# Three instead of two of the five probability chunks turned through DRAM, with their splitting moved between engines

### What is the reference?

```python
q = _rope(_rmsnorm(einsum('bsd,ed->bse', x, Wq)), pos)      # k likewise; v without norm
k_all = concatenate([kc, k]); v_all = concatenate([vc, v])  # 640 keys
scores = where(valid, einsum('bqhd,bkhd->bhqk', q, k_all) * SCALE, -1e30)
probs = softmax(scores, axis=-1)
o = einsum('bhqk,bkhd->bqhd', probs, v_all)
x = x + einsum('bse,de->bsd', o, Wo)
```

### Which lines change?

`LATE` goes from 2 to 3, so that two chunks are left to TensorE's transposes. ScalarE makes the high part of the late chunks between the second and third exponential instead of before the first, and scales the last head's probabilities itself. The low part is done by chunks: two on GpSimd, among the scalings of the other heads, and one on VectorE. TensorE multiplies the high parts first and the low parts after them, and does the whole query projection ahead of both. GpSimd rotates the queries before it norms the key; VectorE does the query rope before it splits the attended values, and the sums of squares after. `q_rot` shares the memory of `q_a`.

```diff
-LATE = 2
+LATE = 3
...
+        def late_part(t, k):
+            return late(t).rearrange("p (i c x) -> p i c x", c=LATE, x=QH * PAGE)[:, :, k, :]
...
# GpSimd
-            def late_lo(n):
+            def late_lo(n, k):
                 gp.wait_ge(s_lh, n)
-                gp.tensor_tensor(late(pTl), f32(late(pTl)), f32(late(pTh)), ALU.subtract).then_inc(s_ll, 1)
+                gp.tensor_tensor(late_part(pTl, k), f32(late_part(pTl, k)), f32(late_part(pTh, k)),
+                                 ALU.subtract).then_inc(s_ll, 1)
...
-                if not is_step(n, 1):
-                    late_lo(number(gp, n - 1))
...
-                for h in range(QH):
+                for h in range(QH - 1):
+                    if h == 1 and not is_step(n, 1):
+                        late_lo(number(gp, n - 1), 0)
                     form_wait(gp)
                     gp.wait_ge(s_ri[h], n)
                     gp.tensor_scalar(prob[:, h, :], prob[:, h, :], row_inv[:, h:h + 1], 1.0, ALU.mult,
                                      ALU.mult).then_inc(s_pn, 1)
+                if not is_step(n, 1):
+                    late_lo(number(gp, n - 1), 1)
...
                 keys(n)
+                rotate(n)
                 normed_key(n)
-                rotate(n)
                 values(n, 1 - u)
                 query_scale(n)
...
# ScalarE
+            def last_head(n):
+                h = QH - 1
+                act.wait_ge(s_ri[h], n)
+                act.activation(prob[:, h, :], prob[:, h, :], ACT.Copy, scale=row_inv[:, h:h + 1]).then_inc(s_pna, 1)
...
-                if not is_step(n, 1):
-                    late_hi(number(act, n - 1))
                 for h in range(QH):
+                    if h == 2 and not is_step(n, 1):
+                        late_hi(number(act, n - 1))
                     act.wait_ge(s_s, n * QH - (QH - 1 - h))
                     act.activation(prob[:, h, :], prob[:, h, :], ACT.Exp, bias=neg_max[:, h:h + 1], scale=-1.0,
                                    accum_out=row_sum[:, h:h + 1]).then_inc(s_e, 1)
...
                     project(n, 1 - u)
+                    last_head(n)
+                    square_queries(n)
                     keys(n)
                     attended(n)
                     values(n, 1 - u)
...
-                    square_queries(n)
...
# VectorE
+            def late_lo(n):
+                dve.wait_ge(s_lh, n)
+                lo(late_part(pTl, LATE - 1), f32(late_part(pTl, LATE - 1)), late_part(pTh, LATE - 1)).then_inc(s_lld, 1)
...
             def turn_late(n):
-                dve.wait_ge(s_pn, n * QH)
+                dve.wait_ge(s_pn, n * (QH - 1))
+                dve.wait_ge(s_pna, n)
...
                 inverse(1)
+                if not is_step(n, 1):
+                    late_lo(number(dve, n - 1))
                 inverse(2)
                 inverse(3)
...
                     if first_new_wq(g, b):
                         split_wq(g + 1, 1 - w, (2, 3))
-                    else:
-                        rope_k(n, shifted(b, 1), 1 - u)
+                    rope_k(n, shifted(b, 1), 1 - u)
                     turn_late(n)
+                    rope_q(n, shifted(b, 1))
                     attended(n)
-                    if first_new_wq(g, b):
-                        rope_k(n, shifted(b, 1), 1 - u)
-                    rope_q(n, shifted(b, 1))
+                    square_sums(n)
...
# TensorE
-                    if not first_new_wq(g, b):
-                        next_kv((2, 3))
-                    project_q(next_w, (0, 1), next_xs)
+                    next_kv((2, 3))
+                    project_q(next_w, range(C), next_xs)
                 if not is_step(n, 1):
-                    pe.wait_ge(s_ll, n - 1)
+                    pe.wait_ge(s_lh, n - 1)
                     for c in LATE_CHUNKS:
-                        ins = mm3(ps[:, 6, :], both(v[1 - u], c), late_cols(c), False, c == LATE_CHUNKS[-1])
+                        vh, vl = both(v[1 - u], c)
+                        ph, _ = late_cols(c)
+                        pe.matmul(ps[:, 6, :], vh, ph, start=False, stop=False)
+                        pe.matmul(ps[:, 6, :], vl, ph, start=False, stop=False)
+                    pe.wait_ge(s_lld, n - 1)
+                    pe.wait_ge(s_ll, (n - 1) * (LATE - 1))
+                    for c in LATE_CHUNKS:
+                        vh, _ = both(v[1 - u], c)
+                        _, pl = late_cols(c)
+                        ins = pe.matmul(ps[:, 6, :], vh, pl, start=False, stop=c == LATE_CHUNKS[-1])
                     ins.then_inc(s_pv, 1)
-                if first_new_wq(g, b):
-                    next_kv((2, 3))
-                if not last:
-                    project_q(next_w, (2, 3), next_xs)
```

More of the change, by code:

```diff
@@ L161, in cond_resid_kernel @@
         q_a = at("q_a", 89088, [P, QH, D], F32)
-        q_b = at("q_b", 91136, [P, QH, D], F32)
-        q_rot = at("q_rot", 147456, [P, QH, D], F32)
+        q_b = at("q_b", 147456, [P, QH, D], F32)
         k_a = at("k_a", 121856, [P, D], F32)
@@ L167, in cond_resid_kernel @@
         k_rot = at("k_rot", 68864, [P, D], F32)
-        prob_turned = at("prob_turned", 93184, [P, D // PAGE, LATE, QH, PAGE], F32)
+        prob_turned = at("prob_turned", 91136, [P, D // PAGE, LATE, QH, PAGE], F32)
         qTh, qTl = pair("qT", 97280, 99328, [P, QH * S])
@@ L247, in cond_resid_kernel @@
         s_vnh = sem("v_new_hi")
+        s_pna = sem("last_head_prob_ready")
+        s_lld = sem("late_pT_lo_by_vector")
         s_kms, s_kpow = sem("k_mean_square"), sem("k_rstd_ready")
@@ L644, in rotate @@
                 terms = q_terms0 if is_step(n, 0) else (q_a, q_b)
-                gp.tensor_tensor(q_rot[:], terms[0][:], terms[1][:], ALU.add).then_inc(s_qr, 1)
+                gp.tensor_tensor(terms[0][:], terms[0][:], terms[1][:], ALU.add).then_inc(s_qr, 1)
             def query_scale(n):
@@ L1197, in rope_q @@
                                   ALU.mult).then_inc(s_qab, 1)
-                dve.tensor_reduce(sumsq[:, 0:QH], junk[:, 0:QH, :], mybir.AxisListType.X, ALU.add).then_inc(s_sum, 1)
             def rope_k(n, b, u):
@@ L1217, in turn_late, with square_sums @@
                 ins.then_inc(s_lt, 1)
+            def square_sums(n):
+                dve.tensor_reduce(sumsq[:, 0:QH], junk[:, 0:QH, :], mybir.AxisListType.X, ALU.add).then_inc(s_sum, 1)
             def queries(n):
@@ L1231, in _ @@
             rope_q(0, 0)
+            square_sums(0)
             add_block2(1)
@@ L1526, in turn_queries @@
                 pe.wait_ge(s_qr, n + 1)
+                turned = q_terms0[0] if is_step(n, 0) else q_a
                 for h in range(QH):
-                    ins = pe.transpose(ps[:, 4, cut(h)], q_rot[:, h, :], ident[:])
+                    ins = pe.transpose(ps[:, 4, cut(h)], turned[:, h, :], ident[:])
                 ins.then_inc(s_qtt, 1)
@@ L1620, in turn @@
                     for h in range(QH):
-                        if k == 0:
-                            pe.wait_ge(s_pn, n * QH - (QH - 1 - h))
+                        if k == 0 and h < QH - 1:
+                            pe.wait_ge(s_pn, n * (QH - 1) - (QH - 2 - h))
+                        elif k == 0:
+                            pe.wait_ge(s_pna, n)
                         ins = pe.transpose(ps[:, k % 4, cut(h)], prob[:, h, cut(chunks[k])], ident[:])
```

### What did one profiled run look like?

The page is one execution under the profiler, slowest core; times in us unless marked ns, Lnnn a source line. Parts: engine busy times, 40 slices in busy tenths (PEclk is TensorE's granted clock), DMA queues, the critical chain, the costliest instruction groups (busy, mean ns, idle before and its releaser), DMA issues.

```text
span 1330.1 us, 23926 instructions
## 1 busy us (share of the span) xinstructions
PE 1310.3 (99%) x7240; PEld 1135.2 (85%) x7240; DVE 1000.8 (75%) x2232; ACT 772.3 (58%) x1561; POOL 916.1 (69%) x1097
## 2 busy tenths in 40 slices
PE   8999999999999999999999999999999999999998
PEld 7788877878878888888888888888888888888886
DVE  4644422978878888788888888887888788887876
ACT  4744310466666666666666666666666666655574
POOL 0333143778887778778877887788778877887762
PEclk9999999999999999999999999999999999999999
DMA  8666575345556555655555555566555655545545
GB/s 198 224 234 229 193 263 186 103 128 163 155 159 181 152 164 152 191 158 157 163 167 156 165 172 170 157 164 175 162 160 146 187 157 163 156 137 149 140 159 190
DMA packets 266216, 225.62 MB, mean 170 GB/s; under 512 B 149254, under 2 KB 226183, under 8 KB 262919
## 3 DMA queue, kind: packets, MB, share of 16 engines
q1 hardware_dynamic: 262024, 190.91, 50.3%
q0 software_dynamic: 4096, 33.56, 7.4%
HBM read 185.07 MB, written 72.89 MB: 194 GB/s over the span
## 4 chain that ended last, share of the span: by engine, by line
PE 90%; DVE 5%; issue 1%; ACT 1%; POOL 1%; DMA 1%; SPq 0%; DVEq 0%; POOLq 0%; ACTq 0%
PE ps L1334 22%; PE ps L1335 22%; PE ps L1336 22%; PE ps L1539 8%; PE ps L1623 6%; PE ps L1543 4%; PE ps L1528 2%; POOL prob L698 1%; PE ps L1356 1%; DVE w_lo L985 1%; PE ps L1534 1%; DVE prob L1257 1%; POOL q_rot L645 0%; PE ps L1436 0%; PE ps L1435 0%
## 5 line engine op out<-in xcount | busy, mean ns | idle before, releaser
L1257 DVE CUSTOM_DVE_ANT_0 prob<-ps,row_mask,neg_scale 128x640 f32<-128x640 f32 x256 | 223.8, 883 | 55.9 <-PE ps L1336 49.5
L932 ACT ACTIVATE prob<-prob,neg_max 128x640 f32<-128x640 f32 x256 | 212.4, 830 | 69.2 <-DVE neg_max L1257 68.7
L698 POOL TENSOR_SCALAR prob<-prob,row_inv 128x640 f32<-128x640 f32 x256 | 203.3, 808 | 40.6 <-DVE row_inv L1265 36.9
L665 POOL TENSOR_TENSOR pT_lo<-pT_lo,pT_hi 128x1024 fp32r<-128x1024 f32 x63 | 152.2, 2415 | 80.3 <-ACT pT_hi L719 80.3
L601 POOL DMA_DIRECT2D kv_rows<-in_kv x128 | 62.5, 489 | 148.6 <-issue 106.1
L1334 PE MATMUL ps<-kT_hi,qT_hi 128*128 128x320 f32 x512 | 158.9, 310 | 1.5 <-ACT acc L719 1.1
L1335 PE MATMUL ps<-kT_lo,qT_hi 128*128 128x320 f32 x512 | 158.2, 309 | 0.0
L1336 PE MATMUL ps<-kT_hi,qT_lo 128*128 128x320 f32 x512 | 158.0, 309 | 0.0
L1334 PE MATMUL ps<-pT_hi,v_hi 128*128 128x512 f32 x320 | 131.7, 412 | 0.5 <-POOL pT_lo L665 0.5
L719 ACT ACTIVATE qT_hi<-ps 128x512 fp32r<-128x512 f32 x64 | 38.2, 597 | 156.6 <-PE ps L1528 156.6
L1336 PE MATMUL ps<-pT_hi,v_lo 128*128 128x512 f32 x320 | 126.4, 395 | 0.0
(11 more groups left out here) (248 smaller groups left out, 3751.5 us busy)
## 6 DMA issues: line engine op xcount, KB each, us to landing
kv_rows<-in_kv POOLq DMA_DIRECT2D x128, 256.0 KB, 4.6
prob_rows<-prob_turned SPq DMA_DIRECT2D x63, 512.0 KB, 2.6
pT_lo<-prob_rows SPq DMA_DIRECT2D x252, 128.0 KB, 2.8
k_in<-kv_rows SPq DMA_DIRECT2D x256, 64.0 KB, 3.1
v_in<-kv_rows SPq DMA_DIRECT2D x64, 256.0 KB, 3.5
wq_in<-in_wq SPq DMA_DIRECT2D x32, 384.0 KB, 4.4
row_mask<-mask_rows SPq DMA_DIRECT2D x64, 160.0 KB, 3.7
w_in<-in_w SPq DMA_DIRECT2D x9, 1024.0 KB, 6.3
```

The costliest lines, as they stand in the source:

```text
L665: gp.tensor_tensor(late(pTl), f32(late(pTl)), f32(late(pTh)), ALU.subtract).then_inc(s_ll, 1)
L698: gp.tensor_scalar(prob[:, h, :], prob[:, h, :], row_inv[:, h:h + 1], 1.0, ALU.mult, ALU.mult).then_inc(s_pn, 1)
L932: act.activation(prob[:, h, :], prob[:, h, :], ACT.Exp, bias=neg_max[:, h:h + 1], scale=-1.0, accum_out=row_sum[:, h:h + 1]).then_inc(s_e, 1)
L1257: dve.tensor_tensor_reduce(out=prob[:, h, :].rearrange("p (k n) -> p k n", k=2), in0=ps[:, bank:bank + 2, 0:KHALF], in1=row_mask[u][:].rea ...
```

### How long did it take before?

| what | value |
| --- | --- |
| median of 3 runs | 1331.07 us (1330.66 to 1331.66) |
| the profiled execution: its own time, its span | 1331.73 us, 1330.1 us |
| busy: PE, DVE, POOL, ACT | 1310.3, 1000.8, 916.1, 772.3 us |
| chain that ended last, by engine | PE 90%, DVE 5%, the others 1% each or less |
| two successive steps in the chain: start of the first turn of probabilities | 717.43 us and 733.24 us, 15.81 us apart |
| granted TensorE clock | full in all 40 slices |

### Did it help?

Run time went up by 7.3%.

The changed kernel takes 1427.9 us (median; 1426.67 to 1429.24) against 1331.26 us: ratio 1.0725, 95% interval 1.0712 to 1.0738. That is 97 us slower, about 1.56 us for each of 62 steps. It was forecast at 1373 us, range 1320 to 1392.

What follows compares the result with a forecast made beforehand. A masking-to-query-scale loop was to overtake TensorE's 15.81 us step: 14.59 + 0.5 + 0.65 - 0.64 + 1.35 = 16.45, nearly 16.5 us with handovers. About 0.68 us over 62 steps adds about 42 us: 1373 us, range 1320 to 1392.

Steps and rivals of the forecast that it cites:

- a loop over rope, rotation, key's norm and query scale: From first masked scores through exponentials, DRAM transposes and GpSimd's query scale to the next masking: 14.59 us growing to 16.45 us.
- GpSimd's second low part ends some 0.6 us after TensorE wants it: At TensorE's low products: a wait of some 0.6 us, claimed to fall inside the already longer step.
- the path to DRAM later: ScalarE and VectorE before the DRAM transposes: start about 0.5 us later; third transpose adds 0.65, moved subtraction takes off 0.64.
- the key's norm joins the loop with 1.35 us: On GpSimd, the key's norm now stands behind the rotation and so adds 1.35 us to the loop.
- TensorE's own step would shrink by 0.44 us: On TensorE, four of twelve transposes leave each step, 0.44 us of 1.31, with the products the same in number.
- the other side: Loop handovers overlap more than summed, TensorE keeps the pace and 0.44 us per step come through: about 1304 us; faster, chance 0.22.

### Why was the prediction wrong?

The main cause of the 97 us: TensorE must wait for two low parts of the late chunks that GpSimd makes in one row with its scalings of the heads; that wait is in a loop with TensorE's own work and lengthens every step. TensorE waited 68.1 us for it, and with these two low parts left out the kernel took 1364.8 us, 63 us less. VectorE's low part of the third late chunk, which runs beside GpSimd's first, has a share in it: with VectorE's left out alone the kernel took 1403.8 us, 24 us less.

Point by point:

- That a loop over rope, rotation, key's norm and query scale is longer than TensorE's step: right, and well sized. From the start of the masking to the end of the scale it was summed at 16.45 us; in the changed kernel it is 16.51 us (786.34 to 802.85), and without GpSimd's low parts 16.1 us, with a step of 16.31 us from masking to masking. But it did not set the time of the changed kernel; the 1364.8 us (ratio 1.0244) that lie near the 1373 us forecast belong to the kernel without the low parts.
- That GpSimd's second low part ends some 0.6 us after TensorE wants it, "a wait that falls inside the same longer step": this is the step that failed, in its place above all and in its size. The wait is not absorbed: behind it TensorE does the low products, transposes, output projection, turns and products, 6.74 us, then the scores that the next masking waits for, and that masking starts GpSimd's row again. From masking to masking this is 17.28 us, longer than the loop that was summed. To put the query scale 1.3 us earlier changed nothing (1430.7 us), which shows that the summed loop did not set the time. Nor did the place of the first low part: behind the scalings instead of among them the kernel took 1426.1 us. The size is 1.1 us a step (68.1 us, 62 times): VectorE's 0.69 us subtraction held the first low part up, 1.77 us instead of 1.30. With VectorE's left out the wait was 0.55 us a step, the size that was forecast, and the kernel still took 1403.8 us, 73 us more than before the change.
- That the high part between the exponentials, the last head on ScalarE and a third transpose make the path to DRAM later: the parts are right in size (1.47, 0.82 and 1.88 us against about 1.5, 0.75 and 1.94). The transposes began 0.67 us later behind the masking than before the change, where about 0.5 was forecast (793.89 less 786.34 is 7.55 us, against 6.88); GpSimd's third scaling, behind its first low part, ended just ahead of them.
- That the key's norm joins the loop with 1.35 us: right in kind. With GpSimd's low parts left out, putting the norm back ahead of the rotation brought the time from 1364.8 to 1339.7 us, 25 us or 0.40 us a step; beyond that TensorE is the limit again.
- That TensorE's own step would shrink by 0.44 us, so that the other side lay at 1304 us: wrong. With GpSimd's low parts left out and the norm put back, TensorE leads again, and its step is 15.86 us, against 15.81 before. The transposes do take 0.44 us less, but the products moved ahead had covered the split of the next queries: 1.39 us of products remain behind the queries' turn where there were 2.09. TensorE waits 0.15 us, and its first matmul behind the wait takes 0.38 us of the chain instead of 0.15, so that 0.38 of the 0.44 us are lost again. This is read from the two traces; no run put products back behind the turn. Even without the low parts and with the norm put back the change gains nothing (ratio 1.0066).

So of the 97 us 63 come from the low parts on GpSimd, 25 from the key's norm behind the rotation, and about 9 are left against TensorE's own pace. Most of the 9 us lie in one place, the first change of the key head, where the kernel before had its own order. TensorE waits 4.7 us there for the split of the new query weights (1.0 us before), and from the end of that wait its granted clock is 0.50 (1.2 GHz) for about 6 us, where the kernel before had full clock (2.4 GHz) throughout: the 18 matmuls of that query projection took 6.53 us, and in the next step 3.47 us. The changed kernel has the same wait (3.9 us) and the same clock behind it (0.50 from 408 to 412 us), and once more 0.50 from 1381 to 1386 us, behind its last wait for the low parts (3.1 us). The kernels without the low parts do less work, so the parts of the 97 us are prices in this order, not independent ones.

### What carries over to other kernels?

When an engine's wait is found, do not set it aside because a longer loop is already known: close its own loop (what the waiting engine does next, until the engine it waited for starts again) and compare the two sums. Here they were 17.28 and about 16.5 us. A term in such a sum also depends on what runs beside it: two subtractions made ready by the same event, on VectorE and GpSimd, both reading SBUF alone, took longer together here (1.77 us instead of 1.30 for GpSimd's). And before work is taken out of a full engine, look at what the work moved with it was hiding: here a handover took back 0.38 of 0.44 us.

### What did the runs show of the hardware?

VectorE's tensor_tensor with both operands in SBUF held up a GpSimd instruction that ran beside it. GpSimd's 512-column subtraction took 1.77 us where 0.61 us of VectorE's fell on it, and 1.30 us in the kernel where VectorE's was left out; when it met a scaling instead, three scalings took 2.79 us in place of 2.40. The Trainium skill, page "SBUF — State Buffer", section "Who interferes with whom", says "A DVE instruction with two SBUF inputs contends with a GpSimd instruction that reads SBUF" (DVE is VectorE); the trace agrees: 1.77 us against 1.30 us.

The first score matmul of a step (320 columns), which began after a wait for its operands, took 0.38 us of the chain, against 0.15 us for those that follow it, so that a wait of 0.15 us cost nearly 0.4 us.

TensorE's granted clock fell from full (2.4 GHz) to 0.50 (1.2 GHz) during an idle time of 4.7 us, and rose again after about 6 us of matmuls. The 18 matmuls behind the idle time took 6.53 us, and 18 of the same sizes at full clock 3.47 us.
